# Second layer of a four-layer graph network: a second home for the turned rows, the values' projection moved, mask and maximum in one operation

**Profiler page.** One profiled execution on the slowest core, in us unless ns is written; L12 is line 12 of the kernel. 1 busy time (PEld: TensorE's weight loads), 2 busy tenths in 40 slices (PEclk: granted clock), 3 DMA queues, 4 the chain that ended last, 5 costly groups with the idle time before them and its releaser, 6 DMA issues.

```text
span 800.4 us, 18889 instructions
## 1 busy us (share of the span) xinstructions
PE 714.3 (89%) x6545; PEld 640.0 (80%) x6545; DVE 662.3 (83%) x1405; ACT 527.4 (66%) x870; POOL 486.3 (61%) x480
## 2 busy tenths in 40 slices
PE   5999999998689999999999999998788788877997
PEld 4889999998578888888888888887777677767997
DVE  4666776767789999999999999999399999969884
ACT  2565555554377777777777777786478888855662
POOL 2234222122388888888898888888245555546982
PEclk9999999999799999999999999999899999999999
DMA  7441000000000000000000000000000000001333
GB/s 227 151 139 54 0 0 0 0 0 0 1 1 2 1 0 0 0 0 0 0 0 0 0 0 0 0 0 0 1 1 0 0 0 0 0 1 61 124 105 131
DMA packets 20919, 20.02 MB, mean 25 GB/s; under 512 B 1696, under 2 KB 20768, under 8 KB 20896
## 3 DMA queue, kind: packets, MB, share of 16 engines
q1 hardware_dynamic: 20896, 19.73, 7.6%
HBM read 11.34 MB, written 8.39 MB: 25 GB/s over the span
## 4 chain that ended last, share of the span: by engine, by line
PE 66%; DVE 18%; ACT 6%; issue 5%; POOL 2%; DVEq 1%; DMA 1%; SPq 0%; POOLq 0%; ACTq 0%
PE ps L242 21%; PE ps L347 11%; PE ps L233 6%; PE ps L394 6%; PE ps L383 5%; PE ps L257 4%; DVE h_lo L727 4%; PE ps L321 3%; PE ps L544 2%; DVE st L588 2%; PE ps L486 2%; ACT h_t L918 2%; PE ps L407 2%; ACT h_hi L922 2%; DVE xs L829 2%
## 5 line engine op out<-in xcount | busy, mean ns | idle before, releaser
L1217 POOL TENSOR_TENSOR pr<-wstage,mx 128x1024 f32<-128x1024 f32 x64 | 120.8, 1897 | 41.3 <-DVE mx L722 40.8
L1224 POOL TENSOR_TENSOR pr<-pr,rinv 128x1024 f32<-128x1024 f32 x64 | 120.1, 1897 | 7.2 <-DVE rinv L738 7.2
L912 ACT ACTIVATE xn<-xs,nmr,rstd 128x256 f32 (+1 forms) x192 | 99.4, 589 | 31.2 <-POOL nmr L1167 31.1
L1159 POOL TENSOR_TENSOR veps<-mv,eps_c 128x4 f32<-128x4 f32 x64 | 25.2, 394 | 149.3 <-DVE mv L595 149.3
L588 DVE BATCH_NORM_STATS2 st<-xs 128x6 f32 (+1 forms) x256 | 89.3, 411 | 5.5 <-DMA xs<-in_x_dram 4.1
L714 DVE TENSOR_TENSOR wstage<-ps,maskb 128x1024 f32<-128x1024 f32 x64 | 76.2, 1212 | 16.9 <-PE ps L383 16.9
L980 ACT ACTIVATE pr<-pr 128x1024 f32<-128x1024 f32 x64 | 67.9, 1060 | 22.1 <-POOL pr L1217 22.0
L975 ACT ACTIVATE pr_t<-ps 128x512 f32<-128x512 f32 x128 | 69.5, 596 | 16.9 <-PE ps L394 16.9
L722 DVE TENSOR_REDUCE mx<-wstage 128x8 f32<-128x1024 f32 x64 | 76.2, 1212 | 0.5
L731 DVE TENSOR_REDUCE sums<-pr 128x8 f32<-128x1024 f32 x64 | 75.1, 1194 | 0.0
L394 PE MATMUL ps<-ident,pr 128*128 128x128 f32 x512 | 70.4, 281 | 3.5 <-POOL pr L1224 1.9
(11 more groups left out here) (154 smaller groups left out, 2032.8 us busy)
## 6 DMA issues: line engine op xcount, KB each, us to landing
xs<-in_x_dram SPq DMA_DIRECT2D x16, 512.0 KB, 3.5
out_dram<-xs SPq DMA_DIRECT2D x15, 512.0 KB, 2.9
out_dram<-xs SPq DMA_DIRECT2D x2, 256.0 KB, 2.2
wq<-in_L_gnn_Wq_dram SPq DMA_DIRECT2D x1, 256.0 KB, 3.6
wk<-in_L_gnn_Wk_dram SPq DMA_DIRECT2D x1, 256.0 KB, 4.1
wv<-in_L_gnn_Wv_dram SPq DMA_DIRECT2D x1, 256.0 KB, 4.0
w_o<-in_L_gnn_Wo_dram SPq DMA_DIRECT2D x1, 256.0 KB, 5.2
wstage<-in_L_gnn_Wq_dram SPq DMA_DIRECT2D x1, 256.0 KB, 5.4
```

What stands on the lines that cost most here:

```text
L912: i = act.activation(xn[:, b, :], xg(g, b, 1), ACT.Identity, bias=nmr[:, 0, b:b + 1], scale=rstd[:, 0, b:b + 1])
L1217: pool.tensor_tensor(pr[:, half, b2].rearrange("p r f n -> p (r f) n"), sc[:, b2].rearrange("p r f n -> p (r f) n"), bcol(mx[:, b2, :], N) ...
L1224: pool.tensor_tensor(t, t, bcol(rinv[:, 2 * half + b2, :], N), ALU.mult).then_inc(S("prob_ready"), 1)
```

**Old kernel.**

| | before |
|---|---|
| median of the runs | 806.41 us |
| profiled execution: time, span | 802.38 us, 800.4 us |
| busy over the span: PE / PEld / DVE / ACT / POOL | 89% / 80% / 83% / 66% / 61% |
| chain that ended last: PE / DVE / ACT / issue | 66% / 18% / 6% / 5% |
| chain by line: L242 / L347 / L727 / L922 | 21% / 11% / 4% / 2% |
| L714 (mask) / L722 (maximum), each x64 | 76.2 us / 76.2 us |

**Computes.**

```python
h = jnp.maximum(_layernorm(x), 0.0)
x = x + _L0(...)                        # first layer
h = jnp.maximum(_layernorm(x), 0.0)     # second layer, x: (64, 128, 256)
q, k, v = h @ Wq + bq, h @ Wk + bk, h @ Wv + bv        # split in 8 heads of 32
scores = einsum('bqhd,bkhd->bhqk', q, k) / sqrt(32) + (1 - adj) * -1e9
out = einsum('bhqk,bkhd->bqhd', softmax(scores), v)
x = x + (out @ Wo + bo)
...                                     # third and fourth layer
```

**Modification.** The second layer has two homes for the turned rows: the old pair for even groups and the free tile `a_hi` for odd ones; the loops are unrolled by two so that each copy names its home. The high part no longer waits for the values' projection, and that projection moves to the end of TensorE's turn; turning the next group's rows (`turn_next`) moves ahead of the second half, and the second half's scores move ahead of its second turn of probabilities. The mask's addition and the maximum become one operation per head, 8 for each piece, each leaving one column of `mx`; the third layer of the kernel before has that operation at L801. The remaining edits reorder VectorE, ScalarE and GpSimd: one scaling and one inversion cross into the next turn.

```diff
...
         a_lo = (h_hi, h_lo)
+        h1 = ((h_hi[:], h_lo[:]), (a_hi[:, 0], a_hi[:, 1]))
...
-            def project_f(bank, f, w_hi, w_lo, name):
+            def project_f(bank, f, w_hi, w_lo, hs, name):
...
                 cols = slice(f * P, (f + 1) * P)
-                for i, (w, h) in enumerate(((w_hi, h_hi), (w_lo, h_hi), (w_hi, h_lo))):
+                for i, (w, h) in enumerate(((w_hi, hs[0]), (w_lo, hs[0]), (w_hi, hs[1]))):
                     for c in range(C):
...
-            def project_qk(g):
-                if not (isinstance(g, int) and g == 0):
+            def project_qk(g, slot):
+                first = isinstance(g, int) and g == 0
+                if not first:
                     pe.wait_ge(S("masked"), 4 * g)
...
                 pe.wait_ge(lo_ready, g + G + 1)
-                if isinstance(g, int) and g == 0:
+                if first:
                     for f in range(C):
-                        project_f(0, f, q1_hi, q1_lo, "q_done")
+                        project_f(0, f, q1_hi, q1_lo, h1[slot], "q_done")
                     apply_rel(G - 1, 0)
...
                     pe.wait_ge(S("fin0"), G)
-                    for f in range(C):
-                        project_f(2, f, k1_hi, k1_lo, "k_done")
-                else:
-                    for f in range(C):
-                        project_f(2, f, k1_hi, k1_lo, "k_done")
-                        project_f(0, f, q1_hi, q1_lo, "q_done")
+                for f in range(C):
+                    project_f(2, f, k1_hi, k1_lo, h1[slot], "k_done")
+                    if not first:
+                        project_f(0, f, q1_hi, q1_lo, h1[slot], "q_done")
...
             def scores(g, half):
...
-            def v1(g):
+            def v1(g, slot):
...
                 for b in range(GB):
-                    m = proj_n(half_bank(4, b), (h_hi, h_lo), nodes(b), v1_hi, v1_lo)
+                    m = proj_n(half_bank(4, b), h1[slot], nodes(b), v1_hi, v1_lo)
                 m.then_inc(S("v1_done"), 1)
...
             def turn_next(g):
...
-            def l1(g, first_o):
-                project_qk(g)
+            def l1(g, slot, first_o=True):
+                project_qk(g, slot)
                 pe.wait_ge(S("v1_ready"), g)
...
                 apply_p(0, 2 * g - 2)
+                turn_next(g)
                 pe.wait_ge(S("pt_ready"), 8 * g - 4)
                 turn_p(1, 2 * g - 1, 0)
-                turn_next(g)
+                scores(g, 1)
                 turn_p(1, 2 * g - 1, 1)
-                scores(g, 1)
-                v1(g)
                 project_o(2 * g - 2)
                 apply_p(1, 2 * g - 1)
+                v1(g, slot)
...
             pe.wait_ge(su_lo, 1)
-            project_qk(0)
+            project_qk(0, 0)
             scores(0, 0)
...
             scores(0, 1)
-            v1(0)
-            l1(1, False)
-            with pe.Fori(2, G) as g:
-                l1(g, True)
+            v1(0, 0)
+            l1(1, 1, False)
+            with pe.Fori(1, G // 2) as i:
+                for slot in range(2):
+                    l1(2 * i + slot, slot)
...
             def project2(g, pair):
...
             def mask_scores(g, half, b2):
...
                 p = 2 * g + half
-                dve.wait_ge(S("s_done"), p + 1)
                 if not (isinstance(g, int) and p < 1):
                     dve.wait_ge(S("shifted"), 2 * p + b2 - 1)
-                dve.tensor_tensor(sc[:, b2], ps[:, 0:R, b2 * C * N:(b2 + 1) * C * N].rearrange(
-                    "p r (f n) -> p r f n", f=C),
-                    maskb[:].unsqueeze(1).unsqueeze(1).broadcast_to([P, R, C, N]), ALU.add)\
-                   .then_inc(S("masked"), 1)
-            def max_scores(g, half, b2):
-                dve.wait_ge(S("masked"), 4 * g + 2 * half + b2 + 1)
-                dve.tensor_reduce(mx[:, b2, :], sc[:, b2].rearrange("p r f n -> p (r f) n"), AX_X,
-                                  ALU.max).then_inc(S("max_ready"), 1)
-            def lo_1(n):
+                dve.wait_ge(S("s_done"), p + 1)
+                dve.nop(nofuse=True)
+                for r in range(R):
+                    for f in range(C):
+                        o = b2 * C * N + f * N
+                        i = dve.tensor_tensor_reduce(sc[:, b2, r, f, :], ps[:, r, o:o + N], maskb[:], 1.0, LEAST,
+                                                     ALU.add, ALU.max, mx[:, b2, r * C + f:r * C + f + 1])
+                i.then_inc(S("masked"), 1)
+            def lo_1(n, slot):
                 dve.wait_ge(hi_ready, n + 1)
-                dve.tensor_tensor(h_lo[:], h_t[:], f32(h_hi[:]), ALU.subtract).then_inc(lo_ready, 1)
+                dve.tensor_tensor(h1[slot][1], h_t[:], f32(h1[slot][0]), ALU.subtract).then_inc(lo_ready, 1)
...
             def sum_probs(p, half, b2):
...
-            def l1(g, stats_args, has_o, has_y):
-                stats(g + G + 2, *stats_args)
+            def l1(g, slot, stats_args, has_o=True, has_y=True):
                 mask_scores(g, 0, 0)
                 mask_scores(g, 0, 1)
-                max_scores(g, 0, 0)
-                max_scores(g, 0, 1)
+                if has_o:
+                    invert_sums(2 * g - 1, 1, 1)
+                if has_y:
+                    add1(g - 2, 1, 2 * g - 3)
+                stats(g + G + 2, *stats_args)
                 if has_o:
                     o_lo_part(2 * g - 2)
-                if has_y:
-                    add1(g - 2, 1, 2 * g - 3)
                 mask_scores(g, 1, 0)
-                max_scores(g, 1, 0)
                 mask_scores(g, 1, 1)
-                lo_1(g + G + 1)
-                max_scores(g, 1, 1)
+                lo_1(g + G + 1, 1 - slot)
                 sum_probs(2 * g, 0, 0)
                 invert_sums(2 * g, 0, 0)
-                sum_probs(2 * g, 0, 1)
                 if has_o:
                     add1(g - 1, 0, 2 * g - 2)
+                sum_probs(2 * g, 0, 1)
                 invert_sums(2 * g, 0, 1)
                 sum_probs(2 * g + 1, 1, 0)
-                sum_probs(2 * g + 1, 1, 1)
                 if has_o:
...
                 invert_sums(2 * g + 1, 1, 0)
-                invert_sums(2 * g + 1, 1, 1)
-            l1(0, (2, S("fin0"), G), False, False)
-            l1(1, (3, S("fin0"), G), True, False)
-            with dve.Fori(2, G - 2) as g:
-                l1(g, (g + 2, S("fin0"), G), True, True)
-            l1(G - 2, (0, S("fin1"), 2), True, True)
-            l1(G - 1, (1, S("fin1"), 4), True, True)
+                sum_probs(2 * g + 1, 1, 1)
+            l1(0, 0, (2, S("fin0"), G), False, False)
+            l1(1, 1, (3, S("fin0"), G), True, False)
+            with dve.Fori(1, G // 2 - 1) as i:
+                for slot in range(2):
+                    l1(2 * i + slot, slot, (2 * i + slot + 2, S("fin0"), G))
+            l1(G - 2, 0, (0, S("fin1"), 2))
+            l1(G - 1, 1, (1, S("fin1"), 4))
+            invert_sums(NP - 1, 1, 1)
             stats(2 * G + 2, 2, S("fin1"), 2 * 3)
...
-            def hi_part(n):
+            def hi_part(n, slot):
                 act.wait_ge(ht_ready, n + 1)
-                act.activation(h_hi[:], h_t[:], ACT.Copy).then_inc(hi_ready, 1)
+                act.activation(h1[slot][0], h_t[:], ACT.Copy).then_inc(hi_ready, 1)
...
-            def l1(g, nxt, first=False):
+            def l1(g, slot, nxt, first=False):
...
                     take_k(g, 1)
+                    normalise(G + 1, 1)
                 else:
...
                     take_q(g, 1)
-                if first:
-                    normalise(G + 1, 1)
-                else:
                     for j in range(PB * C):
...
                     o_hi_part(2 * g - 2)
+                h_part(g + G + 1, 0)
+                if not first:
                     for j in range(C):
                         take_turned(2 * g - 1, j)
-                h_part(g + G + 1, 0)
+                hi_part(g + G + 1, 1 - slot)
                 if not first:
...
                 exponent(2 * g, 0, 1)
-                act.wait_ge(S("v1_done"), g + 1)
-                hi_part(g + G + 1)
                 normalise(g + G + 2, nxt)
-                take_v(g)
-                exponent(2 * g + 1, 1, 0)
                 if not first:
                     o_hi_part(2 * g - 1)
+                exponent(2 * g + 1, 1, 0)
+                take_v(g)
                 exponent(2 * g + 1, 1, 1)
...
             act.wait_ge(su_dve, 3)
-            l1(0, 2, True)
-            with act.Fori(1, G - 2) as g:
-                l1(g, g + 2)
-            l1(G - 2, 0)
-            l1(G - 1, 1)
+            l1(0, 0, 2, True)
+            l1(1, 1, 3)
+            with act.Fori(1, G // 2 - 1) as i:
+                for slot in range(2):
+                    l1(2 * i + slot, slot, 2 * i + slot + 2)
+            l1(G - 2, 0, 0)
+            l1(G - 1, 1, 1)
...
             def natural(g, slot):
...
             def shift_scores(g, half, b2):
                 p = 2 * g + half
```

(15 more changed lines are left out.)

**Effect.** The kernel now needs 1.5% less time.

The kernel after takes 791.33 us (median of 4 runs, 789.77 to 796.18) beside 805.07 us for the kernel before (median of 4 runs): a ratio of 0.9854, 95% interval 0.9807 to 0.9901. The profiled execution has a span of 790.2 us against 800.4.

The account below looks back on a forecast made before the run. TensorE was to set the pace of the second layer's loop at its busy 20.72 us a turn, instead of 21.94. Sixteen turns at 1.2 us give 19 us: 806.4 - 19 = 787; predicted 788 us, range 779 to 800.

Parts of the forecast that it names:

- what ties the turn: Second layer's loop: values' projection, high part (1.07 us), low part (2.12), then next queries and keys; TensorE idle 1.22 of 21.94.
- the low part's 2.12 us: VectorE's write of the low part, after ScalarE's high part, counted as 2.12 us in the second layer's chain.
- that the second home alone takes off the chain: Second home takes the values' projection out of the chain; both parts are written during TensorE's turn, and the projection placed last fills the gap.
- 0.21 us a head: Fused mask and maximum starts every 0.21 us, readout included, as in the third layer; sixteen heads take 3.4 us.
- relief of an engine that doesn't set the pace: VectorE loses 2.5 us a turn through the fused operation, from 20.50 to about 18.0; TensorE sets the pace at 20.72.
- The strongest way to the other side: Fused operation and readout don't overlap on PSUM, 0.37 us a head; VectorE above 22.9 us a turn, about 822 us; slower 0.08.
- 1.2 us a turn: Gain per turn of the second layer's loop from closing TensorE's idle time; sixteen turns give 19 us.
- a little more where reordered waits remain: Allowance that TensorE's turn in the second layer could exceed 20.72 us a little through reordered waits; no size given.
- GpSimd stays at 18.88 us a turn: GpSimd's busy time in the second layer's loop was to stay unchanged at 18.88 us a turn.

**Why the prediction was right, and where its reasons were not.**

**The main cause.** The kernel went from 805.07 to 791.33 us because TensorE no longer waits 0.97 us in each turn of the second layer's loop for the low part of the next group's rows, and a turn fell from 21.94 to 21.27 us. Some 0.88 us of that wait came from GpSimd: the low part, a subtraction on VectorE, took 2.11 us beside GpSimd's subtraction of the maximum, and 1.23 us when that subtraction was held back in the kernel before. TensorE then waited for the low part no longer, with a single home, but the kernel still took 800.20 us, since the scores waited 0.45 us for ScalarE instead and TensorE was busy 0.29 us a turn longer. Of the kernels timed only two gained over 0.5%, and both have the second home and the fused operation. With these two alone and every engine's order left as before, the kernel took 783.35 us and a turn 20.95 us, against 21.94 before. With the homes alone the turn was 21.93 us (800.48 us in all, beside 802.69 before), with the fused operation alone 22.65 (812.18 us beside 804.53, slower). One pair with the fused operation and GpSimd's subtraction held back was not run, so it is not shown that the gain needs the second home.

**Right in part: what ties the turn.** The prediction read a chain from the values' projection through the high and the low part to the next projection of queries and keys, with TensorE idle 1.22 of 21.94 us. TensorE's wait for the low part is gone after the change, and a turn is 21.27 us. When a single home was put back, with the orders of TensorE and ScalarE that go with it, TensorE waited 1.26 us for the low part and the turn was 22.73 us. But the prediction took the low part's 2.12 us for work. With the single home put back it took 2.40 us beside GpSimd's subtraction; at 1.23 us, by estimate, it would have ended before TensorE came free. What the second home brings beside the fused operation is that the low part begins ahead of GpSimd's second subtraction and holds that one up: it took 1.55 us so, and 2.81 us with one pair, where it began just behind that subtraction.

**Wrong: that the second home alone takes off the chain.** The prediction said that both parts can then be written while TensorE does the rest. With the homes alone the low part still ended 7.43 us after the second half's scores began, as before, and TensorE still waited 0.97 us. The low part also waits for VectorE's masks and for GpSimd's running instruction, and the second decides: the low part began 4.86 us after the scores and, 1.23 us long, would have ended at 6.09, before TensorE came free at 6.60 (an estimate from the rows of that run). With the fused operation as well, the maxima are ready sooner and GpSimd no longer idles 2.37 us a turn for the last of them, so that its subtraction begins at 3.30 instead of 4.45 us and the low part ends at 6.28: the same 1.15 us earlier.

**Right in size, wrong in its role: the fused operation.** It was costed at 0.21 us a head and took that on PSUM too; VectorE's turn was forecast at about 18.0 us and came to 18.22. The prediction booked it as relief of an engine that doesn't set the pace. It is a condition of the gain: with mask and maximum put apart in the kernel after, the turn was 22.85 us and the time 814.09.

**The strongest way to the other side did not come.** It had the operation and its readout following each other on PSUM, 0.37 us a head. The next operation starts with the readout of the last, at 0.21 us.

**Mis-sized: 1.2 us a turn.** It was 0.67. Of the 1.22 us that TensorE stood idle only 0.97 was the wait for the low part; the other 0.25, for the turned rows, was no part of the chain and stayed. The prediction allowed for "a little more where reordered waits remain", and these took half of it. The values' projection placed last fills no gap that the old order left: with homes and fused operation in the old orders TensorE has neither the wait for the low part nor the 0.33 us for the mask that comes with turning the next rows earlier. A turn is 20.95 us there, 0.99 less than before, which is near the 1.2. The reordering thus costs 21.27 - 20.95 = 0.32 us a turn, some 5 us over 15 turns. The two kernels were timed in separate comparisons (ratios 0.9750, 0.9698 to 0.9803, and 0.9854, 0.9807 to 0.9901). Of the 7.3 us between their profiled spans (782.9 and 790.2 us) the stretch from first to last scores has 4.6 (322.9 and 327.5). The rest lies outside the loop and its cause is not shown; in the 24 us behind the last scores the mean granted clock was 1.00 in the one and 0.86 in the other. Which single move of the reordering costs what stays open too: TensorE's order taken back alone made TensorE wait 2.09 us for ScalarE, whose order is made for the new one.

**Wrong: GpSimd stays at 18.88 us a turn.** It came to 19.82, since one subtraction a turn stretched from 1.90 to 2.85 us beside the low part.

**Luck in the time.** The 791.33 us lie near the predicted 788 because the home and the fused operation came in one change. By the prediction's account of the chain the home would have brought the gain by itself, and it brought 2.2 us, all in the first turn. The forecast gain was about 18 us, the measured one 13.7.

**What to carry to other kernels.**

Before a buffer is doubled to cut a wait, list all that the held-up operation waits for: here the second home took away one of three conditions, the values' projection, and the wait stayed at 0.97 us until the fused operation moved the one that decided, GpSimd's subtraction. Read an operation's duration against its shortest instance (the low part has 1.23 and 2.11 us): the difference is a wait inside it that no idle time shows. And time a new buffer and a faster operation once in the old order before reordering four queues, since the orders of TensorE and ScalarE can only be judged together.

**What the runs showed of the hardware.**

VectorE's subtraction of one SBUF tile from another (128x1024) takes 1.23 us when GpSimd is idle, and otherwise ends about 1.1 us after the GpSimd instruction that was running when it began: 2.11 us before, 1.55 with homes and fused operation in the old orders, 2.57 with the homes alone, 2.81 with the fused operation alone, 2.40 with one home put back, 3.38 behind an addition of 2.40. The other way round, a GpSimd subtraction that begins while VectorE's runs took 2.85 us instead of 1.90. The Trainium skill, "SBUF — State Buffer", section "Who interferes with whom", says that a VectorE instruction with two SBUF inputs contends with a GpSimd instruction that reads SBUF, and that whichever comes second is blocked; the trace agrees, with 1.23 against 1.55 to 3.38 us. That this lock could turn a relief of VectorE into a loss of 0.7 us a turn was not expected: the faster masks let GpSimd start its second subtraction just ahead of the low part.
